# FFT attention spectra, keys, values and queries made one pair ahead, inside the cross attention

**Profile.** The page is one execution under the profiler, slowest core; times in us unless marked ns, Lnnn a source line. Parts: engine busy times, 40 slices in busy tenths (PEclk is TensorE's granted clock), DMA queues, the critical chain, the costliest instruction groups (busy, mean ns, idle before and its releaser), DMA issues.

```text
span 1005.6 us, 18197 instructions
## 1 busy us (share of the span) xinstructions
PE 815.6 (81%) x7024; PEld 610.5 (61%) x7024; DVE 539.0 (54%) x1357; ACT 446.8 (44%) x861; POOL 240.4 (24%) x231
## 2 busy tenths in 40 slices
PE   5869877999867879799876987799975648799865
PEld 3757747467645667466754775657763437466753
DVE  3753634687254743478446553478624343478424
ACT  2533322777433323477544322277623103387522
POOL 0010021554011012356111002166301111356101
PEclk9867779899987958899998856899997758899977
DMA  8300000000000000000000000000000000000000
GB/s 294 121 12 2 2 11 11 1 2 1 1 1 15 2 11 12 1 1 1 2 1 11 2 2 11 1 0 2 1 1 1 10 1 1 1 1 1 2 0 11
DMA packets 11572, 14.17 MB, mean 14 GB/s; under 512 B 1365, under 2 KB 10330, under 8 KB 11098
## 3 DMA queue, kind: packets, MB, share of 16 engines
q1 hardware_dynamic: 11482, 12.96, 3.8%
HBM read 11.91 MB, written 1.05 MB: 13 GB/s over the span
## 4 chain that ended last, share of the span: by engine, by line
PE 41%; issue 9%; DVE 7%; ACT 3%; POOL 3%; POOLq 0%; DVEq 0%; ACTq 0%
PE ps L1012 4%; PE ps L1029 3%; PE ps L1038 3%; PE ps L1049 3%; PE ps L855 2%; PE ps L862 2%; PE ps L1051 2%; PE ps L1050 2%; POOL rstd L1488 2%; PE ps L1076 1%; PE ps L838 1%; PE ps L1058 1%; PE ps L874 1%; DVE stats L1641 1%; PE ps L1352 1%
## 5 line engine op out<-in xcount | busy, mean ns | idle before, releaser
L1488 POOL TENSOR_TENSOR rstd<-rstd,minus_half 128x2 f32<-128x2 f32 (+1 forms) x48 | 37.7, 788 | 273.9 <-DVE rstd L1649 273.9
L1240 POOL TENSOR_TENSOR even<-even 128x512 f32<-128x512 f32 x64 | 81.1, 1267 | 86.9 <-issue 74.5
L1138 ACT ACTIVATE even<-ps,D_nb 128x128 f32<-128x128 f32 (+1 forms) x256 | 86.6, 421 | 20.9 <-DVE D_nb L1198 16.0
L1125 ACT ACTIVATE D_sw<-ps 32x512 f32<-32x512 f32 x128 | 75.3, 588 | 17.7 <-PE ps L1012 10.7
L1012 PE MATMUL ps<-even,D_w_sb 128*128 128x512 f32 x128 | 78.2, 702 | 3.6 <-ACT even L1117 3.5
L1145 ACT ACTIVATE even<-ps 128x768 f32<-128x768 f32 x64 | 51.9, 811 | 38.6 <-PE ps L1038 38.0
L1038 PEld LDWEIGHTS ps<-pack_A_sb,even 128*128 128x128 f32 x384 | 43.0, 144 | 38.6 <-issue 34.8
L1049 PE MATMUL ps<-even 128*128 128x65 f32 x256 | 52.8, 288 | 12.5 <-ACT even L1145 12.5
L1029 PE MATMUL ps<-even 64*128 64x128 f32 (+1 forms) x512 | 59.3, 350 | 0.0
L1038 PE MATMUL ps<-pack_A_sb,even 128*128 128x128 f32 x384 | 55.2, 281 | 4.8 <-DVE even L1208 4.8
L1049 PEld LDWEIGHTS ps<-even 128*128 128x128 f32 x256 | 38.6, 190 | 33.3 <-ACT even L1145 33.3
(11 more groups left out here) (253 smaller groups left out, 1795.7 us busy)
## 6 DMA issues: line engine op xcount, KB each, us to landing
C_wi_sb<-in_C_wi SPq DMA_DIRECT2D x1, 2048.0 KB, 8.1
C_wo_sb<-in_C_wo SPq DMA_DIRECT2D x1, 2048.0 KB, 12.5
x<-in_x SPq DMA_DIRECT2D x5, 256.0 KB, 3.3
ctx<-in_ctx SPq DMA_DIRECT2D x4, 256.0 KB, 2.9
D_w_sb<-in_D_w SPq DMA_DIRECT2D x1, 1024.0 KB, 14.2
out<-ysum SPq DMA_DIRECT2D x4, 256.0 KB, 2.3
even<-in_F_w SPq DMA_DIRECT2D x2, 256.0 KB, 3.2
D_wv_sb<-in_D_wv SPq DMA_DIRECT2D x1, 512.0 KB, 14.9
```

The lines of the kernel that those rows point to most:

```text
L1125: ins = act.activation(D_sw[dst, kind, :], ps[src, proj_bank(n), :], ACT.Copy, scale=-1.0)
L1138: ins = act.activation(D_p[:, u % 2, hh, keys], ps[:, 2 + 2 * (u % 2) + hh, keys], ACT.Exp, bias=D_nb[:, u % 2, t, hh:hh + 1])
L1240: pool.tensor_tensor(D_qk[:, hp % 2, kind, :], D_t[:, kind, 0, :], D_t[:, kind, 1, :], ALU.add)\
L1488: pool.tensor_tensor(x, x, half, ALU.pow).then_inc(rstd_ok.sem, 1)
```

**Starting point.**

| what | before |
| --- | --- |
| time, median of 3 runs (lowest to highest) | 1008.61 us (1003.74 to 1013.74) |
| the profiled execution: its time, its span | 1007.38 us, 1005.6 us |
| granted TensorE clock, mean over the span | 0.857 |
| TensorE (PE) busy | 815.6 us, 81% |
| VectorE (DVE) busy | 539.0 us, 54% |
| ScalarE (ACT) busy | 446.8 us, 44% |
| GpSimd (POOL) busy | 240.4 us, 24% |

**Computes.**

```python
x = ln(x + windowed_attn(x))               # A: 16 heads of 8, windows of 3 x 32 tokens
x = ln(x + fft_attn(x, ctx, ctx))          # B: see below
x = ln(x + moe(x))                         # C: 8 experts, top 2
x = ln(x + rope_attn(ln(x)))               # D: 16 heads of 64, causal
x = ln(x + cross_attn(ctx, x))             # E: queries from x, keys = values from ctx
x = ln(x + ternary_ffn(x))                 # F: gelu, layernorm, ternary weights

def fft_attn(query, key, value):
    Q, K, V = (linear(t, W, b) per head)
    corr = irfft(rfft(Q) * conj(rfft(K))).mean(-1)       # one score for each lag
    top_w, top_idx = top_k(corr, 5);  top_w = softmax(top_w)
    out = sum_i top_w[i] * roll(V, top_idx[i])           # done as a product of spectra
    return linear(out, Wo, bo)
```

**Change tried.** The first five pieces of B leave the 24 slots and run one pair earlier, in stage E of the pair before (for pair 0, ahead of the loop). The rest of B's chain takes earlier slots. Since bank 7 then holds the queries through stages E and F, what used it there goes elsewhere: the values of A, the queries of E, a transpose of F, and the output of F, whose two rows now share bank 6, as one accumulation that VectorE awaits as a whole. `B_cF`, `B_xF` and `B_kv` lie at other addresses, and GpSimd's sum `x1_bo` is made in stage C.

```diff
 # TensorE, B: ctx_spectrum, x_spectrum, kv, q now come from B_front_tensor
-            return [None, ctx_spectrum, x_spectrum,
-                    lambda: kv(0), lambda: kv(1), q,
-                    None, None, correlation,
+            return [None, None, None,
+                    None, correlation, None,
                     None, None, None,
-                    None, None, None,
-                    None, shifts_T, shift_spectrum,
-                    None, None, inverse,
-                    None, output, lambda: C_x_T(pe, p)]
+                    None, None, shifts_T,
+                    None, shift_spectrum, None,
+                    None, inverse, None,
+                    output, None, None,
+                    None, lambda: C_x_T(pe, p), None]
 # VectorE, B
-            return [None, None, None,
-                    None, products, head_sums,
-                    None, None, best_lags,
-                    None, lags_as_float, weighted_shifts,
-                    None, None, sum_shifts,
-                    None, None, real_part,
+            return [products, head_sums, None,
+                    best_lags, None, None,
+                    lags_as_float, weighted_shifts, None,
+                    sum_shifts, None, None,
+                    real_part, None, None,
                     None, None, None,
-                    output, None, None]
+                    output, None, None,
+                    None, None, None]
-        def stage_E_tensor(pe, p, more):
+        def stage_E_tensor(pe, p, more, units):
+            if units:
+                ctx_spectrum, x_spectrum, kv, q_spectrum = B_front_tensor(pe, p + 1)
+            if more:
+                start_A_tensor_xT(pe, p + 2)
+            if units:
+                ctx_spectrum()
             if more:
                 start_A_tensor_qk(pe, p + 2)
+            if units:
+                x_spectrum()
             for r in range(ROWS):
                 pe.wait_ge(*x4_ok(p, r + 1))
...
             mm.then_inc(E_s_ps.sem, 1)
             if more:
                 start_A_tensor_v(pe, p + 2, 0)
+            if units:
+                kv(0)
             pe.wait_ge(*E_exp(p, 1))
...
             mm.then_inc(E_pT_ps.sem, 1)
+            if units:
+                kv(1)
             pe.wait_ge(*E_v_sb(p, 1))
...
             if more:
                 start_A_tensor_v(pe, p + 2, 1)
+            if units:
+                q_spectrum()
 # ScalarE, E: the copies of the spectra stand ahead of E's first copy, kv(0) behind the
 # exponentials, kv(1) behind the copy of E_pT
 # TensorE and VectorE, F
-        F_XT_BANKS, F_Y_BANKS = (0, 7), (7, 6)
+        F_XT_BANKS, F_Y_BANK = (0, 6), 6
...
-                        mm = pe.matmul(ps[:, F_Y_BANKS[r], 128 * t:128 * t + 128], F_nT[:, k, tokens], F_w2[:, k, :],
-                                       start=k == 0 and t == 0, stop=k == FF // 128 - 1 and t == 1)
+                        mm = pe.matmul(ps[:, F_Y_BANK, SEQ * r + 128 * t:SEQ * r + 128 * t + 128], F_nT[:, k, tokens], F_w2[:, k, :],
+                                       start=r == 0 and k == 0 and t == 0, stop=r == ROWS - 1 and k == FF // 128 - 1 and t == 1)
...
-                dve.wait_ge(*F_y_ps(p, r + 1))
+                dve.wait_ge(*F_y_ps(p, ROWS))
 # TensorE, ahead of the loop over pairs
             start_A_tensor_scores(pe, 1)
+            ctx_spectrum, x_spectrum, kv, q_spectrum = B_front_tensor(pe, 0)
+            ctx_spectrum()
+            x_spectrum()
+            kv(0)
+            kv(1)
+            q_spectrum()
```

More of the change, by code:

```diff
@@ L231, in decoder @@
         x2 = sb("x2", [128, TILES, DIM])
-        B_cF, B_xF = even([128, ROWS, SEQ]), even([128, ROWS, SEQ])
-        B_kv = even([128, ROWS, 2, 2 * DIM])
         B_prod = even([128, 4, ROWS, DIM])
@@ L300, in decoder @@
         F_nT = even([128, FF // 128, TOK])
+        B_cF, B_xF = even([128, ROWS, SEQ]), even([128, ROWS, SEQ])
+        B_kv = even([128, ROWS, 2, 2 * DIM])
         w_A = signal("w_A", 0)
@@ L376, in chunk_of, with start_A_scalar_xT @@
             return divmod(CPU * u + c, SEQ // CHUNK)
-        def start_A_scalar_q(act, p):
+        def start_A_scalar_xT(act, p):
             act.wait_ge(*A_xT_ps(p, 1))
@@ L384, in start_A_scalar_q @@
                            ACT.Copy).then_inc(A_xT_sb.sem, 1)
+        def start_A_scalar_q(act, p):
             act.wait_ge(*A_q_ps(p, 1))
             act.wait_ge(*A_s_ps(p, 0))
-            if not isinstance(p, int):
-                act.wait_ge(*D_wo_ps(p - 1, 0))
             act.activation(A_qr[:], ps[:, 2, :], ACT.Identity, bias=A_bq[:]).then_inc(A_q_sb.sem, 1)
@@ L424, in stages_AB_scalar, with start_A_tensor_xT @@
                             exps(u + 2)
-        def start_A_tensor_qk(pe, p, x=x0, come=None):
+        def start_A_tensor_xT(pe, p, x=x0, come=None):
             pe.wait_ge(*(come or x_in(p, 16)))
@@ L431, in start_A_tensor_qk @@
             mm.then_inc(A_xT_ps.sem, 1)
+        def start_A_tensor_qk(pe, p):
             pe.wait_ge(*A_xT_sb(p, 1))
@@ L435, in start_A_tensor_qk @@
             pe.matmul(ps[:, 3, :], A_wk[:], xT, start=True, stop=True).then_inc(A_k_ps.sem, 1)
-        V_BANKS = (0, 7, 1, 2)
+        V_BANKS = (0, 1, 2, 3)
         def start_A_tensor_v(pe, p, half):
@@ L578, in stages_AB_vector, with B_front_tensor @@
                 normalise_A(A_UNITS - 1)
-        def B_tensor(pe, p):
+        def B_front_tensor(pe, p):
             bank = ps[:, 7, :]
@@ L588, in ctx_spectrum @@
                 pe.wait_ge(*c_in(p, 16))
-                pe.wait_ge(*var_ok(p, 0))
                 for r in range(ROWS):
@@ L622, in q, with B_tensor @@
                 mm.then_inc(B_q_ps.sem, 1)
+            return ctx_spectrum, x_spectrum, kv, q
+        def B_tensor(pe, p):
+            bank = ps[:, 7, :]
             def correlation():
@@ L659, in output, with B_front_scalar @@
                 mm.then_inc(B_y_ps.sem, 1)
-            return [None, ctx_spectrum, x_spectrum,
-                    lambda: kv(0), lambda: kv(1), q,
-                    None, None, correlation,
+            return [None, None, None,
+                    None, correlation, None,
                     None, None, None,
-                    None, None, None,
-                    None, shifts_T, shift_spectrum,
-                    None, None, inverse,
-                    None, output, lambda: C_x_T(pe, p)]
-        def B_scalar(act, p):
+                    None, None, shifts_T,
[3 more added lines that the diff above has]
+                    None, lambda: C_x_T(pe, p), None]
+        def B_front_scalar(act, p):
             bank = ps[:, 7, :]
@@ L683, in kv, with B_scalar @@
                 act.activation(B_kv[:, r].rearrange("p a c -> p (a c)"), bank, ACT.Copy).then_inc(B_kv_sb.sem, 1)
+            return ctx_spectrum, x_spectrum, kv
+        def B_scalar(act, p):
+            bank = ps[:, 7, :]
             def weights():
@@ L703, in x2_T @@
                 act.activation(C_xT[:], bank, ACT.Copy).then_inc(C_xT_sb.sem, 1)
-            return [None, ctx_spectrum, x_spectrum,
-                    lambda: kv(0), lambda: kv(1), None,
+            return [None, None, None,
                     None, None, None,
-                    None, weights, None,
+                    weights, None, None,
+                    None, None, shifts_T,
+                    None, shift_spectrum, None,
+                    None, inverse, None,
                     None, None, None,
-                    None, shifts_T, shift_spectrum,
-                    None, None, inverse,
-                    None, None, x2_T]
+                    None, x2_T, None]
         def G_times_V(eng, dst, i, part):
@@ L1241, in stage_D_gpsimd @@
                     .then_inc(D_qk_ok.sem, 1)
-        E_XT_BANKS, E_Q_BANKS, E_Y_BANKS = (1, 4), (7, 5), (6, 4)
+        E_XT_BANKS, E_Q_BANKS, E_Y_BANKS = (1, 4), (0, 5), (6, 4)
         def of_row(r):
             return slice(SEQ * r, SEQ * r + SEQ)
-        def stage_E_tensor(pe, p, more):
+        def stage_E_tensor(pe, p, more, units):
[5 more added lines that the diff above has]
+                ctx_spectrum()
             if more:
                 start_A_tensor_qk(pe, p + 2)
+            if units:
+                x_spectrum()
             for r in range(ROWS):
@@ L1290, in stage_E_tensor, with stage_E_scalar @@
                 start_A_tensor_v(pe, p + 2, 1)
-        def stage_E_scalar(act, p, more):
+            if units:
+                q_spectrum()
+        def stage_E_scalar(act, p, more, units):
+            if units:
+                ctx_spectrum, x_spectrum, kv = B_front_scalar(act, p + 1)
+            act.wait_ge(*D_wo_ps(p, HP))
+            if more:
+                start_A_scalar_xT(act, p + 2)
+            if units:
+                ctx_spectrum()
             if more:
                 start_A_scalar_q(act, p + 2)
+            if units:
+                x_spectrum()
             for r in range(ROWS):
```

(30 more changed lines are left out.)

**Effect.** Change in run time: -2.6%.

The kernel went from 1008.94 us (median of 4, 1003.74 to 1013.74) to 983.86 us (median of 4, 979.30 to 987.23). The ratio is 0.9738, with a 95% interval of 0.9695 to 0.9781. The profiled execution of after took 987.23 us, with a span of 985.4.

What follows compares the result with a forecast made beforehand. Bound where the change acts by TensorE and hand-offs, not one busy engine. Terms: -23 + 3 - 12.7 + 12 + 8 = -12.7 us, taken as -15 for other late slots' room: 993.5 us, range 977 to 1008.

Steps and rivals of the forecast that it cites:

- 8.3 us out of the first two units: Shared stage: without spectra, keys, values and queries, two windowed units of 17.7 us shrink to 4.7 each, 8.3 us less.
- the 3.3 us wait for the layernorm: End of the shared stage: TensorE's 3.3 us wait before it transposes is hidden by the chain's earlier slots.
- 11.6 were forecast: Shared stage of pairs 1 and 2: 11.6 us less for each, or 23 us.
- The last pair's wait of 12.65 us: Last pair, no windowed attention beside it: VectorE's 12.65 us wait for the queries goes, -12.7 us in the sum.
- Pair 0 was to lose 3 us: Pair 0: gains the same 11.6 us, but its front alone ahead of the loop takes 14.9 us; loses about 3.
- The cross attention was to pay 12 us: Cross attention: spectra add about 3 us, key-value pieces about 2; 5 in pairs 0 and 1, 2 in pair 2.
- The shared bank was to cost 8 us: Feed-forward output: first row's layernorm waits for the other half of 4.01 us; 2 us in four pairs.
- The way to end slower: Windowed units at TensorE's lower clock: 4.7 us becomes 7.4, gain 2.9 per pair, about 1012 us; over 1% slower 0.09.
- the sum of -12.7 us: Whole kernel: -23 + 3 - 12.7 + 12 + 8 = -12.7 us.
- the -15 that the forecast settled on: Whole kernel: -12.7 us taken as -15, as the other late slots also get a little room.

**Why the prediction was right, and where its sizes were off.**

The forecast was 993.5 us (977 to 1008), about 15 us less; the kernel took 983.86 us, against 1008.94 before, 25.1 less. The direction, the place and the mechanism held; three terms were too dear, and one agreement is partly luck.

The main cause is TensorE's work leaving the stage in which the FFT attention of one pair runs beside the windowed attention of the next (the shared stage). Nearly every microsecond of it lay on the path there: with half of the spectra's matmuls and the bias matmuls of keys, values and queries left out of the old kernel, and all copies and waits kept, the time fell by 19.2 us to 989.51. The work left out was estimated at 19.7 us of TensorE's time, 5.0 in each of three stages and 4.7 in the last pair. With the front (spectra, keys, values and queries) moved but the rest of the FFT chain in its old slots, the kernel took 990.46 us, 18.2 us under the 1008.70 of the old kernel in the same rounds.

- The forecast took 8.3 us out of the first two units of windowed attention in the third pair, 17.7 us less twice the 4.7 of the next unit. They took 9.3 us after the change, 8.4 less. That the figures agree so closely is in part luck: the unit of 4.7 us held the FFT attention's correlation and ran at a granted clock of 1.00, while the two units after hold the correlation once and ran at 0.74 in the mean. With the rest of the chain in its old slots they held no correlation, ran at 0.50 and took 10.2 us.
- The forecast hid the 3.3 us wait for the layernorm at the end of the stage: it fell to 1.0. The new slots as a whole were worth 6.6 us (983.86 against 990.46), in spite of a new wait of 4.8 us in the third pair, in which TensorE stands at the transposes of the summed shifts until VectorE has made them. Together the stage lost 12.8 and 13.0 us in pairs 1 and 2, where 11.6 were forecast.
- The last pair's wait of 12.65 us, VectorE's for the queries, was to go: it went, and that stretch is 13.6 us shorter.
- Pair 0 was to lose 3 us, as its front stands alone ahead of the loop. The profile shows 6.3 lost up to the first router matmul, but the opening ran at a granted clock of 0.50 after and 0.86 before (26 to 50 us). At like clock pair 0 is ahead: by 1.9 us (139.7 against 141.6) of the old kernel with only the feed-forward bank changed, which opened at 0.50, and by 2.6 (130.8 against 133.4) where the changed kernel without spectra, keys and values in the cross attention and the old kernel both opened at 0.86. The front alone took 15.5 us (76.81 to 92.35 in the trace of the changed kernel), near the 14.9 assumed; so what pair 0's own stage gave back was more than the 11.6 us put down for it.
- The cross attention was to pay 12 us: the mis-sized term. By the two traces it paid 6.3 (3.1, 3.1, 0.9 and -0.7 by pair; the last hosts no front). The forecast took TensorE's idle 0.98 us ahead of the first transposes as all the room there was. But TensorE waited in other places of that stage too, for copies, the second row's layernorm, the softmax and the layernorm at its end, 5.95 us in all, and the front filled all but 0.80 of it: 8.2 us more work for 3.1 us more time. The spectra's copies were covered by the windowed attention's matmuls between them, so the first transposes moved by 2.1 us and the key-value pieces added 1.0. In pair 2, with no windowed work, the front's work fell into idle time: the stage took 21.6 us with it and 21.7 without spectra, keys and values. With these left out it was back at 18.1 us in both full pairs. That kernel was timed 11.2 us faster than the changed one, though; where the rest, beyond the 5.8 us of these stages, comes from stays open.
- The shared bank was to cost 8 us, 2 in each pair. The second row's chain ends the layernorm, not the first's, so of the 2 us that the first row waits only 1.4 show (from the last matmul's end to the layernorm's, 5.3 us against 3.9 in the second pair), 5.3 in four pairs. And 0.93 us in each of three pairs came back from a piece that the forecast did not count: GpSimd's sum moved away from VectorE's last normalisation, which fell from 1.53 to 0.60 us. That leaves 2.5 us. The feed-forward as a whole grew by 3.8 us in the trace of the changed kernel, by 0.6 in that with the old slots and not at all in that without spectra, keys and values in the cross attention (83.6 against 84.0), with the same feed-forward code. Alone, in the old kernel, the shared bank made the time 1021.75 us, about 13 more (8.0 more than the old kernel's executions at about the same mean granted clock); its trace puts only 2.0 us of that into the feed-forward, and where the rest comes from stays open.
- The way to end slower was windowed units at the lower clock, 7.4 us each. The lower clock came: the first sums took 1.88 us again, and with the old slots both first units ran at 0.50 throughout. But a unit without the correlation took 5.1 us there, not 7.4, and in the changed kernel the mean granted clock of the third pair's stage rose from 0.72 to 0.79. (The 1012 us named for this case follow from the sum of -12.7 us; from the -15 that the forecast settled on it is about 1010.)

Summed by the two traces: -39.3 in the shared stages of pairs 1 to 3, +6.3 in the cross attention, +3.8 in the feed-forward, +6.3 in the opening and pair 0's shared stage, +2.7 in the stages that did not change is -20.2 us, the difference of the spans. The medians differ by 25.1: the profiled execution of before took 1007.38 us, 1.6 under its median, that of after 987.23, 3.4 over its own. Its opening at the lower clock fits this, and its mean granted clock of 0.857 is the lowest of the four (0.860, 0.860 and 0.868 in the others); no trace of another execution shows it.

**What to carry to other kernels.**

Where two jobs share a stage and TensorE is busy nearly all of it (47.8 of 54.1 us here), work that needs nothing from that stage is worth moving to one where TensorE waits for layernorms and softmaxes: 8 to 9 us came out of each full stage by the move (13 with the new places of the rest of the chain) for 3 us where the work went. Price the host by all the waits that the new work can fill (5.95 us of TensorE's idle time in the cross attention), not by the idle time ahead of the first instruction it delays (0.98 us). When a neighbouring stretch serves as the price, look at what else it holds and at which clock it ran. Cut two profiles into stages at the same marks before comparing them, and set an unchanged opening apart.

**What the runs showed of the hardware.**

TensorE's clock in the opening differs from execution to execution with the same code. From 26 to 50 us it was granted 0.86 in the kernel before and in the one without the front in the cross attention, and 0.50 (the lower level, 1.2 GHz) in the four others, although TensorE was counted busy 23.7 to 23.8 of those 24 us. The kernel with only the shared bank has the opening of the kernel before, the one without the front that of the changed kernel, so the code does not decide it. In the shared-bank kernel this stretch and pair 0's stage ended 8.2 us later, 0.8% of the span. The Trainium skill, "TensorE: Matmul & The Clock Gate", section "What's actually happening", says that the number of slow matmuls at a kernel's start varies from run to run with the same kernel. The traces agree that it varies; here it is a stretch that begins 26 us into the kernel.

VectorE's normalisation of a 128x128 tile took 1.28 us when GpSimd's 1.25 us sum had begun 0.06 us earlier, and 0.35 us with nothing beside it. It ended 0.09 us after GpSimd did. The Trainium skill, "SBUF — State Buffer", section "Who interferes with whom", says that the two engines share a pair of ports, and that where a VectorE instruction in a two-port mode meets one of GpSimd, the first to issue holds the pair for its whole instruction and the other is blocked. The trace agrees with a VectorE that is blocked until GpSimd ends; the mode itself is in no trace.
